# Cross-attention in a decoder layer: row maxima transposed in f32, and VectorE's queries cast moved behind the first maximum

## The chip, the cores and the metric

The kernel runs on one core of a Trainium2 chip. The metric is the time of one execution on the device, in microseconds (us), as the median of several runs. The core has five engines that work side by side, each in the order of its own instruction list: TensorE (PE: matrix products and transposes, results in PSUM), VectorE (DVE), ScalarE (ACT), GpSimd (POOL) and SyncE (SP, which here only starts DMA transfers). They wait for one another through semaphores.

## What is computed

A decoder layer for 16 sequences ("tiles" below) of 128 positions by 256 features: a gated recurrent mixer, a cross-attention over a context of 128 positions with 32 heads of 8 dimensions, and a quantised feed-forward part, each followed by a residual and a layer norm. The change is in the cross-attention:

```python
q = (x @ Wq).reshape(b, n, N_HEADS, HEAD_DIM)
k, v = jnp.split(ctx @ Wkv, 2, axis=-1)        # then reshaped to heads
q = apply_axial_rope(q, pos_map)
k = apply_axial_rope(k, ctx_pos_map)
logits = jnp.einsum('bqhd,bkhd->bhqk', q, k) * scale
w = jax.nn.softmax(logits, axis=-1)
attn = jnp.einsum('bhqk,bkhd->bqhd', w, v)
attn = attn.reshape(b, n, N_HEADS * HEAD_DIM)
return attn @ Wout + bout                      # then residual and layer norm
```

## The kernel before

**Stages.** The attention is a software pipeline over the 16 tiles. Each engine has a function `step` that is called once per turn, for 22 turns; inside it, small functions named after an operation are called with a `lag`: in turn s, `queries(0)` works on tile s, `rowmax(1, c)` on tile s-1, `maxima(2)` on tile s-2, and so on. The order in which these calls stand at the end of each `step` is written by hand, and it is the order in which the engine executes. Turns 0 to 2 are mixed with the last steps of the recurrent mixer and with the transposes of the feed-forward weights; turns 8 to 15 run as a hardware loop over four turns at a time.

**Heads in four chunks.** A turn handles the 32 heads of a tile in four chunks c = 0 to 3 of eight heads. TensorE's `logits(lag, c)` (L1048) writes the eight 128x128 score matrices of a chunk to two PSUM banks, `ps_L`, and VectorE's `rowmax(lag, c)` (L943) reduces them to 128x8 row maxima in the tile `M`. There is one `ps_L`, so the logits of a chunk wait for the maximum of the chunk before (`max_done`), and the maximum waits for its logits (`L_done`). The chunks of a tile are spread over two turns: chunks 0, 1 and 2 of tile s-1 late in turn s, and chunk 3 of it (`logits(2, 3)`, `rowmax(2, 3)`) early in turn s+1.

**The shift.** After chunk 3 the 128x32 maxima are negated and scaled to f16 by VectorE (`negate`, L952, tile `MN`), transposed by TensorE (`maxima`, L1059, to 32x128 in PSUM, `ps_m`), copied out by VectorE (`maxima`, L961, tile `MT`), and written by four small DMA transfers (`shifts`, L709) into one row of the transposed queries. The second product of queries and keys (`logitsT`, L1074, to `ps_P`) then gives scores with the maximum already subtracted, of which ScalarE takes the exponential (L864, tile `PB`), and TensorE multiplies by the values (`values`, L1090). `sums` (L1103), `heads` (L1114) and `output` (L1124) turn the result round and apply Wout.

**Queries and keys.** GpSimd rotates the queries (`rotate`, L754 to L758, result `RQ`) and the keys (result `RK`). VectorE casts each to f16 (`queries`, L930, tile `QA`; `keys`, L919, tile `KA`), and GpSimd then adds the low part (`queries_low`, L795, which waits for `q1_done` of L930; `keys_low`, L785). GpSimd's order in a turn is fixed:

```python
            keys_low(1)
            means(5)
            queries(0)
            deviation(5)
            queries_low(0)
            keys(0)
```

So the keys of tile s are rotated behind `queries_low` of tile s, and VectorE's `keys(0)` waits for them (`rk_done`). SyncE then transposes QA and KA by DMA (L730, L720).

**VectorE's small operations.** Besides the four maxima, VectorE's turn has `normal` (L997, the layer norm's last step), `reciprocal` (L970) and `heads` (L979, both for the softmax's division), `residual` (L988), and the operations above.

Of the kernel before, what the change touches and what calls it, by code (L numbers as in the profile page):

```python
# [24 lines left out]
ALU = mybir.AluOpType  # L25
# [3 lines left out]
F16 = mybir.dt.float16  # L29

P = 128
# [5 lines left out]
def wait(eng, sem, value):  # L37

    if isinstance(value, int) and value <= 0:
        return  # L40
    eng.wait_ge(sem, value)
# [454 lines left out]
SHIFT_ROW = 32768.0  # L496
# [117 lines left out]
def attention_layer(nc, ctx, res, ctx_in, B, S, D, H, HD):  # L614
# [6 lines left out]
    X1, QS, region_k, region_g, region_t, ident, ident16, K, psum, psum16, WkvS, WoutS, qcos, qsin, kcos, ksin, exp_scale = res  # L621
    DC = D // P
    R = P // 4
    NT = H // 4
    NCH = 4
# [4 lines left out]
    def sb(name, shape, dt=F32):  # L630
        return ctx.enter_context(nc.sbuf_tensor(name, shape, dt))

    def sem(name):
        return ctx.enter_context(nc.semaphore(name))
# [9 lines left out]
    nq = NT * P // 2  # L644
    QT = [region_t[:, i * nq:(i + 1) * nq].bitcast(F16).rearrange("p (n q) -> p n q", q=P) for i in range(NB)]
    KT = [sb(f"kt{i}", [P, NT, P], F16) for i in range(NB)]
    M = sb("M", [P, 4, NT]); MN = sb("MN", [P, 4, NT], F16); MT = sb("MT", [H, P], F16)
    PB = [sb(f"PB{i}", [P, 2, HC // 2, P]) for i in range(2)]
    PO = sb("PO", [P, NCH, P]); rs = sb("rs", [P, H]); AT = sb("AT", [P, H, HD]); ATT = sb("ATT", [P, DC, P])
    Y = X1; X2 = X1  # L650
# [6 lines left out]
    rq_prod = sem("rq_prod"); rq_done = sem("rq_done"); rk_prod = sem("rk_prod"); rk_done = sem("rk_done")  # L657
    q1_done = sem("q1_done"); k1_done = sem("k1_done"); q2_done = sem("q2_done"); k2_done = sem("k2_done")
    KT_in = [sem(f"KT_in{i}") for i in range(2)]; QT_in = [sem(f"QT_in{i}") for i in range(2)]
    L_done = sem("L_done"); max_done = sem("max_done"); mn_done = sem("mn_done"); mT_done = sem("mT_done")  # L660
    MT_done = sem("MT_done"); shift_in = sem("shift_in"); LT_done = sem("LT_done"); exp_done = sem("exp_done")
    pv_done = sem("pv_done"); PO_done = sem("PO_done"); poT_done = sem("poT_done"); rs_done = sem("rs_done")
    AT_done = sem("AT_done"); aT_done = sem("aT_done"); ATT_done = sem("ATT_done"); y_done = sem("y2_done")
# [2 lines left out]

    ps_L = psum[:, 0:2, :].rearrange("p b (h k) -> p b h k", k=P)
    ps_P = psum[:, 2:4, :].rearrange("p b (h k) -> p b h k", k=P)
    ps_m = psum16[0:H, 4, 0:P]
    ps_kv = psum[:, 5, :]  # L670
    ps_c = psum[:, 5, 0:P]
    ps_v = psum[:, 6, :].rearrange("p (n q) -> p n q", q=P)
# [6 lines left out]
    def col(t):  # L679
        return slice(t, t + 1) if isinstance(t, int) else bass.ds(t, 1)  # L680

    def slots(c):

        return 4 * (c // 2), 2 * (c % 2)

    def landed(t, i):

        return 16 * (t // 2 + 1) if isinstance(t, int) else (t + 2 - i) * 8
# [217 lines left out]
    def vector(dve):  # L906
        dve.wait_ge(filled, 4)

        def step(ph, *ts):
            def keys(lag):  # L910

                t = ts[lag]
                if t is None:
                    return
                i = (ph - lag) % 2
                dve.wait_ge(rk_done, t + 1)
                wait(dve, KT_in[i], landed(t - 2, i))
                ka = KA[i][:].rearrange("p h (r d) -> p h r d", d=HD)
                dve.tensor_copy(ka[:, :, 0:3:2], RK[:].rearrange("p (h d) -> p h d", d=HD).unsqueeze(2)  # L919
                                .broadcast_to([P, H, 2, HD])).then_inc(k1_done, 1)  # L920

            def queries(lag):

                t = ts[lag]
                if t is None:
                    return
                i = (ph - lag) % 2
                dve.wait_ge(rq_done, t + 1)
                wait(dve, QT_in[i], landed(t - 2, i))
                dve.tensor_copy(QA[i][:, :, 0:2 * HD].rearrange("p h (r d) -> p h r d", r=2),  # L930
                                RQ[:].rearrange("p (h d) -> p h d", d=HD).unsqueeze(2)
                                .broadcast_to([P, H, 2, HD])).then_inc(q1_done, 1)

            def rowmax(lag, c):

                t = ts[lag]
                if t is None:
                    return
                dve.wait_ge(L_done, NCH * t + c + 1)
                if c == 0:  # L940
                    wait(dve, mn_done, t)
                n, j = slots(c)
                dve.tensor_reduce(M[:, j:j + 2, n:n + 4], ps_L, AX.X, ALU.max).then_inc(max_done, 1)  # L943

            def negate(lag):

                t = ts[lag]
                if t is None:
                    return
                dve.wait_ge(max_done, NCH * t + NCH)  # L950
                wait(dve, mT_done, t)
                dve.tensor_scalar(MN[:], M[:], -1.0 / SHIFT_ROW, None, ALU.mult).then_inc(mn_done, 1)  # L952

            def maxima(lag):

                t = ts[lag]
                if t is None:
                    return
                dve.wait_ge(mT_done, t + 1)
                wait(dve, shift_in, 64 * t)  # L960
                dve.tensor_copy(MT[:], ps_m).then_inc(MT_done, 1)  # L961

            def reciprocal(lag):

                t = ts[lag]
                if t is None:
                    return
                dve.wait_ge(poT_done, t + 1)
                wait(dve, AT_done, t)
                dve.reciprocal(rs[:], ps_heads[:, :, HD]).then_inc(rs_done, 1)  # L970

            def heads(lag):

                t = ts[lag]
                if t is None:
                    return
                dve.wait_ge(rs_done, t + 1)
                wait(dve, aT_done, t)
                dve.tensor_tensor(AT[:], ps_heads[:, :, 0:HD], rs[:].unsqueeze(2).broadcast_to([P, H, HD]),  # L979
                                  ALU.mult).then_inc(AT_done, 1)  # L980

            def residual(lag):

                t = ts[lag]
                if t is None:
                    return
                dve.wait_ge(y_done, t + 1)
                dve.scalar_tensor_tensor(out=Y[:, t, :], in0=ps_y, scalar=1.0, in1=X1[:, t, :], op0=ALU.mult,  # L988
                                         op1=ALU.add, accum_out=ysum[:, col(t)]).then_inc(Y_done, 1)

            def normal(lag):

                t = ts[lag]
                if t is None:
                    return
                dve.wait_ge(rstd_done, t + 1)
                dve.tensor_scalar(X2[:, t, :], Y[:, t, :], nmean[:, col(t)], rstd[:, col(t)], ALU.add,  # L997
                                  ALU.mult).then_inc(X2_done, 1)

            normal(6)  # L1000
            reciprocal(4)
            rowmax(2, 3)
            negate(2)
            heads(4)
            maxima(2)
            queries(0)
            rowmax(1, 0)
            rowmax(1, 1)
            residual(4)
            keys(0)  # L1010
            rowmax(1, 2)
        return step

    def tensor(pe):
        def step(ph, *ts):
# [36 lines left out]
            def maxima(lag):  # L1052

                t = ts[lag]
                if t is None:
                    return
                pe.wait_ge(mn_done, t + 1)
                wait(pe, MT_done, t)
                pe.transpose(ps_m, MN[:].rearrange("p j t -> p (j t)"), ident16[:]).then_inc(mT_done, 1)  # L1059

            def logitsT(lag, c):

# [68 lines left out]
            values(3, 0)  # L1131
            logitsT(3, 2)
            maxima(2)
            heads(4)
            logits(1, 0)
# [307 lines left out]
def decoder_layer(nc, x, ctx_in, pos, Wi, Wf, Wg, Wo, gnw, Wq, Wkv, Wout, bout, w_gate, w_up, w_down, out):  # L1443
# [6 lines left out]
    with ExitStack() as ctx:  # L1450
        def sb(name, shape, dt=F32):
# [23 lines left out]
        mixer = mixer_layer(nc, ctx, (X, QS, region_w, region_g, ident, ident16, ones, K, psum, psum16, WqS, boutS,  # L1475
                                      wmean), x, (Wi, Wf, Wg, Wo), gnw, B, S, D)
        attn = attention_layer(nc, ctx, (X, QS, region_k, region_g, region_t, ident, ident16, K, psum, psum16, WkvS,
                                         WoutS, qcos, qsin, kcos, ksin, exp_scale), ctx_in, B, S, D, H, HD)
        ffw = ffn_weights(nc, ctx, (FW, region_k, region_w, ident16, ones, wmean, psum, psum16), w_gate, w_up, w_down,
# [258 lines left out]
```

## Time and profile before

| | us |
|---|---|
| three runs | 386.2, 395.8, 395.97 |
| median | 395.8 |
| the profiled execution, of which the traces are | 386.2 |
| its span from first to last instruction | 384.5 |

Busy time over the span: PE 274.7 us (71%), DVE 287.1 (75%), ACT 237.0 (62%), POOL 218.9 (57%). The mean granted clock of TensorE was 0.895 of full speed. The attention's turns take the stretch from about 125 us to 311 us; from 172 us to 277 us they follow each other at 8.5 to 9.5 us each. The share of busy time is a mean over stages with different limits; what ends a wait in one stage is read from the timeline and from the chain of work that ended last.

### The profile page before, as it was taken

The page shows a single profiled execution, that of the slowest core. Times are in us where ns is not written, and L with a number is a line of the kernel's source. Part 1 is how long each engine was busy: PE and PEld are TensorE (multiplying, and loading weights), DVE is VectorE, ACT ScalarE, POOL GpSimd, SP SyncE. Part 2 cuts the span into 40 slices and gives each one's busy share as a digit, 9 for nine tenths or more (in the row PEclk, how much of TensorE's full clock was granted, in tenths as well). Part 3 has the DMA queues.
Part 4 walks back from the last instruction along what each step waited for, and adds up shares of the span by engine and source line. Part 5 has one row for each costly group of instructions (what it writes and reads, how often), then busy time and mean ns, then how long its engine had stood idle before and what let it go on. Part 6 is the DMA issues. An engine that isn't in the chain of part 4 may idle for free.

```text
span 384.5 us, 9850 instructions
## 1 busy us (share of the span) xinstructions
PE 274.7 (71%) x3140; PEld 175.3 (46%) x3140; DVE 287.1 (75%) x643; ACT 237.0 (62%) x485; POOL 218.9 (57%) x531
## 2 busy tenths in 40 slices
PE   0262562847767167678999999999987486989862
PEld 0131342535555145445555655566554233645441
DVE  3936889996896244567888888888864449999972
ACT  4349254426666132166777777677757438999993
POOL 5301255573687785646888888778611114676673
PEclk9996568778999756699999999999989869999998
DMA  7992000000000122315443334334500000010111
GB/s 183 329 315 49 0 3 0 0 1 0 0 2 1 27 48 43 63 24 78 70 85 66 67 65 64 62 73 85 73 16 3 0 0 2 14 43 32 36 43 55
DMA packets 53042, 20.38 MB, mean 53 GB/s; under 512 B 42256, under 2 KB 52240, under 8 KB 53008
## 3 DMA queue, kind: packets, MB, share of 16 engines
q1 hardware_dynamic: 53008, 19.95, 23.6%
q8 instruction: 18, 0.29, 0.3%
q14 instruction: 16, 0.13, 0.1%
HBM read 9.32 MB, written 2.10 MB: 30 GB/s over the span
## 4 chain that ended last, share of the span: by engine, by line
PE 26%; DVE 14%; POOL 12%; issue 10%; ACT 4%; DMA 2%; SPq 1%; DVEq 1%; POOLq 0%; ACTq 0%
PE psum L1090 7%; DVE M L943 6%; PE psum L1048 4%; PE psum L1074 4%; PE psum L1032 3%; PE psum L1392 3%; PE psum L1124 2%; DVE region_q L1367 2%; ACT PB L864 1%; PE psum L1114 1%; SPq L709 1%; DMA region_t<-MT 1%; DMA kt<-KA 1%; DVE KA L919 1%; DVE fxabs L1417 1%
## 5 line engine op out<-in xcount | busy, mean ns | idle before, releaser
L943 DVE TENSOR_REDUCE M<-psum 128x8 f32<-128x1024 f32 x64 | 77.6, 1213 | 22.7 <-PE psum L1048 22.4
L864 ACT ACTIVATE PB<-psum,exp_scale 128x1024 f32<-128x1024 f32 x64 | 71.6, 1118 | 21.7 <-PE psum L1074 21.5
L1090 PE MATMUL psum<-PB,region_g 128*32 128x128 f32 x1024 | 42.9, 287 | 0.3 <-ACT PB L864 0.3
L1392 PE MATMUL psum<-FW,FXT 128*128 128x512 f16 x128 | 31.8, 393 | 7.3 <-DVE FXT L1372 5.4
L1090 PEld LDWEIGHTS psum<-PB,region_g 128*32 128x32 f32 x1024 | 24.9, 112 | 19.6 <-issue 15.7
L1048 PE MATMUL psum<-kt,region_t 32*128 32x128 f16 x512 | 26.6, 225 | 9.6 <-DVE M L943 8.1
L1074 PE MATMUL psum<-region_t,kt 32*128 32x128 f16 x512 | 25.8, 220 | 3.6 <-ACT PB L864 2.5
L1048 PEld LDWEIGHTS psum<-kt,region_t 32*128 32x128 f16 x512 | 15.1, 95 | 23.8 <-DVE M L943 14.9
L1335 ACT ACTIVATE region_q<-psum,gs 128x512 f32<-128x512 f32 x32 | 20.5, 681 | 6.6 <-PE psum L1392 6.5
L873 ACT ACTIVATE PO<-psum 128x512 f32<-128x512 f32 x16 | 9.6, 598 | 21.8 <-PE psum L1090 21.8
L1367 DVE TENSOR_TENSOR region_q<-region_q,psum 128x512 f32<-128x512 f32 x32 | 20.8, 684 | 2.9 <-ACT region_q L1335 1.6
L1392 PEld LDWEIGHTS psum<-FW,FXT 128*128 128x128 f16 x128 | 11.7, 101 | 23.7 <-issue 7.3
L1074 PEld LDWEIGHTS psum<-region_t,kt 32*128 32x128 f16 x512 | 15.6, 94 | 12.3 <-ACT PB L864 7.0
L1032 PE MATMUL psum<-WkvS,CT 128*128 128x512 f32 x32 | 19.0, 676 | 2.4 <-ACT CT L835 2.4
L382 PE MATMUL psum<-ident,U 128*128 128x128 f16 x32 | 3.8, 252 | 23.6 <-DVE U L282 17.2
L1376 DVE TENSOR_REDUCE habs<-region_q 128x1024 f32 (+1 forms) x16 | 19.5, 1216 | 0.2
L1349 ACT ACTIVATE region_q<-region_q,hq 128x1024 f16<-128x1024 f32 x16 | 18.4, 1148 | 1.8 <-POOL hq L1316 1.7
L1124 PE MATMUL psum<-WoutS,ATT 128*128 128x256 f32 x64 | 19.0, 422 | 0.5 <-ACT ATT L882 0.5
L247 ACT ACTIVATE SH<-H 128x512 f32<-128x512 f32 x8 | 5.0, 630 | 22.7 <-DVE H L340 22.7
L373 PE MATMUL psum<-WqS,X1T 128*128 128x256 f32 x64 | 18.9, 447 | 0.0
L785 POOL TENSOR_TENSOR KA<-RK,KA 128x256 f16<-128x256 f32 x16 | 10.8, 672 | 12.2 <-DVE KA L919 12.2
L795 POOL TENSOR_TENSOR QA<-RQ,QA 128x256 f16<-128x256 f32 x16 | 10.8, 672 | 12.1 <-DVE QA L930 11.7
(211 smaller groups left out, 787.5 us busy)
## 6 DMA issues: line engine op xcount, KB each, us to landing
X<-in_x_dram SPq DMA_DIRECT2D x4, 512.0 KB, 6.9
out_dram<-X SPq DMA_DIRECT2D x16, 128.0 KB, 1.7
region_k<-in_L_ffn_w_gate_dram SPq DMA_DIRECT2D x1, 1024.0 KB, 11.4
region_k<-in_L_ffn_w_up_dram SPq DMA_DIRECT2D x1, 1024.0 KB, 9.8
region_k<-in_L_ffn_w_down_dram SPq DMA_DIRECT2D x1, 1024.0 KB, 10.9
CS<-in_ctx_dram SPq DMA_DIRECT2D x16, 64.0 KB, 1.8
region_t<-MT SPq DMA_DIRECT2D x64, 2.0 KB
region_w<-in_L_attn_Wi_dram SPq DMA_DIRECT2D x1, 256.0 KB, 3.7
```

Of the source, the lines that this page charges most:

```text
L373: ins = pe.matmul(ps_y[:, k], X1T[:, k, j], WqS[:, j], start=(j == 0), stop=(j == DC - 1))
L864: act.activation(PB[c % 2][:], ps_P, ACT.Exp, scale=exp_scale[:, 0:1]).then_inc(exp_done, 1)
L943: dve.tensor_reduce(M[:, j:j + 2, n:n + 4], ps_L, AX.X, ALU.max).then_inc(max_done, 1)
L1032: pe.matmul(ps_kv, CT[:], WkvS[:], start=True, stop=True).then_inc(kv_done, 1)
L1048: ins = pe.matmul(ps_L[:, b, k], QT[i][rows, n + k], KT[i][rows, n + k], start=True, stop=True, tile_position=(R * (j + b), 0))
L1074: ins = pe.matmul(ps_P[:, b, k], KT[i][rows, n + k], QT[i][rows, n + k], start=True, stop=True, tile_position=(R * (j + b), 0))
L1090: ins = pe.matmul(ps_v[R * g:R * g + R, c], V[(ph - lag) % NB][:, h], PB[c % 2][:, g // 2, 2 * (g % 2) + e], start=(e == 0), stop=(e == 1) ...
L1124: ins = pe.matmul(ps_y, ATT[:, n], WoutS[:, n], start=(n == 0), stop=(n == DC - 1))
L1335: act.activation(SG[:, half(n)], ps_gate[n], ACT.Silu, scale=gs[:, n, col(t1_)]).then_inc(sg_done[n], 1)
L1367: dve.tensor_tensor(hh[:, half(n)], SG[:, half(n)], ps_up[n], ALU.mult).then_inc(hh_done[n], 1)
L1376: dve.tensor_reduce(habs[:, col(t1_)], hh, AX.X, ALU.max, apply_absolute_value=True).then_inc(habs_done, 1)
L1392: ins = pe.matmul(psx[n], XT[:, c], w[c][:, half(n)], start=(c == 0), stop=(c == DC - 1))
```

## The change

Four things are altered. TensorE transposes `M` itself, in f32, to an f32 `ps_m`; VectorE's `negate` (L952) and the tile `MN` are gone, and the factor is applied by the instruction that brings the transposed maxima out of PSUM. TensorE's transpose therefore waits for `max_done`, and `rowmax(1, 0)`, which overwrites `M`, for `mT_done`. In VectorE's turn, `reciprocal(4)` stands ahead of `normal(6)`. And `rowmax(1, 0)` stands ahead of `queries(0)`, which is now between the first and the second maximum.

```diff
-    M = sb("M", [P, 4, NT]); MN = sb("MN", [P, 4, NT], F16); MT = sb("MT", [H, P], F16)
+    M = sb("M", [P, 4, NT]); MT = sb("MT", [H, P], F16)
...
-    ps_m = psum16[0:H, 4, 0:P]
+    ps_m = psum[0:H, 4, 0:P]
...
                 if c == 0:
-                    wait(dve, mn_done, t)
+                    wait(dve, mT_done, t)
...
-            def negate(lag):
-
-                t = ts[lag]
-                if t is None:
-                    return
-                dve.wait_ge(max_done, NCH * t + NCH)
-                wait(dve, mT_done, t)
-                dve.tensor_scalar(MN[:], M[:], -1.0 / SHIFT_ROW, None, ALU.mult).then_inc(mn_done, 1)
-
...
-                dve.tensor_copy(MT[:], ps_m).then_inc(MT_done, 1)
+                dve.tensor_scalar(MT[:], ps_m, -1.0 / SHIFT_ROW, None, ALU.mult).then_inc(MT_done, 1)
...
+            reciprocal(4)
             normal(6)
-            reciprocal(4)
             rowmax(2, 3)
-            negate(2)
             heads(4)
             maxima(2)
+            rowmax(1, 0)
             queries(0)
-            rowmax(1, 0)
             rowmax(1, 1)
             residual(4)
             keys(0)
...
-                pe.wait_ge(mn_done, t + 1)
+                pe.wait_ge(max_done, NCH * t + NCH)
                 wait(pe, MT_done, t)
-                pe.transpose(ps_m, MN[:].rearrange("p j t -> p (j t)"), ident16[:]).then_inc(mT_done, 1)
+                pe.transpose(ps_m, M[:].rearrange("p j t -> p (j t)"), ident[:]).then_inc(mT_done, 1)
```

VectorE's list for one whole turn (the one before the hardware loop), in the kernel before: L943 is `rowmax`, in the order of chunks 3, 0, 1, 2; `X` at L997 is the layer norm's result and at L988 the residual.

```order
L997 TENSOR_SCALAR X<-X,n2mean,r2std 128x256 [waits rstd2_done]
L970 RECIPROCAL rs<-psum 128x32 [waits AT_done,poT_done]
L943 TENSOR_REDUCE M<-psum 128x2x4 [waits L_done]
L952 TENSOR_SCALAR MN<-M 128x32 [waits mT_done,max_done]
L979 TENSOR_TENSOR AT<-psum,rs 128x256 [waits aT_done,rs_done]
L961 COPY MT<-psum 32x128 [waits shift_in,mT_done]
L930 CAST QA<-RQ 128x32x16 [waits QT_in0,rq_done]
L943 TENSOR_REDUCE M<-psum 128x2x4 [waits mn_done,L_done]
L943 TENSOR_REDUCE M<-psum 128x2x4 [waits L_done]
L988 SCALAR_TENSOR_TENSOR X,y2sum<-psum,X 128x256 [waits y2_done]
L919 CAST KA<-RK 128x64x8 [waits KT_in0,rk_done]
L943 TENSOR_REDUCE M<-psum 128x2x4 [waits L_done]
```

And with the change (line numbers behind L952 are smaller by 9 on VectorE):

```order
L961 RECIPROCAL rs<-psum 128x32 [waits AT_done,poT_done]
L988 TENSOR_SCALAR X<-X,n2mean,r2std 128x256 [waits rstd2_done]
L943 TENSOR_REDUCE M<-psum 128x2x4 [waits L_done]
L970 TENSOR_TENSOR AT<-psum,rs 128x256 [waits aT_done,rs_done]
L952 TENSOR_SCALAR MT<-psum 32x128 [waits shift_in,mT_done]
L943 TENSOR_REDUCE M<-psum 128x2x4 [waits mT_done,L_done]
L930 CAST QA<-RQ 128x32x16 [waits QT_in0,rq_done]
L943 TENSOR_REDUCE M<-psum 128x2x4 [waits L_done]
L979 SCALAR_TENSOR_TENSOR X,y2sum<-psum,X 128x256 [waits y2_done]
L919 CAST KA<-RK 128x64x8 [waits KT_in0,rk_done]
L943 TENSOR_REDUCE M<-psum 128x2x4 [waits L_done]
```

The MN row is gone, the reciprocal has gone up past the layer norm, and the cast of QA has gone down past one maximum.

TensorE's list around the transpose of the maxima, in a turn at the start of the pipeline, in the kernel before:

```order
L1074 MATMUL psum<-region_t,kt 128x128 [waits exp_done]
L1074 MATMUL psum<-region_t,kt 128x128 x7
L1059 MATMUL psum<-ident,MN 32x128 [waits MT_done,mn_done]
L1048 MATMUL psum<-kt,region_t 128x128 [waits max_done,KT_in0,QT_in0]
L1048 MATMUL psum<-kt,region_t 128x128 x7
```

And with the change (line numbers smaller by 10 on TensorE):

```order
L1064 MATMUL psum<-region_t,kt 128x128 [waits exp_done]
L1064 MATMUL psum<-region_t,kt 128x128 x7
L1049 MATMUL psum<-ident,M 32x128 [waits MT_done,max_done]
L1038 MATMUL psum<-kt,region_t 128x128 [waits max_done,KT_in0,QT_in0]
L1038 MATMUL psum<-kt,region_t 128x128 x7
```

Nothing has moved here; the transpose reads M in place of MN and waits for the maximum itself. GpSimd's list is the same in both, and so are ScalarE's and SyncE's. Of GpSimd's, in both kernels, this piece follows the cast of QA on VectorE:

```order
L795 TENSOR_TENSOR QA<-RQ,QA 128x32x8 [waits q1_done]
L754 TENSOR_TENSOR rkA<-KS,kcos 128x256 [waits k2_done,K_done]
L755 TENSOR_TENSOR rkB<-KS,ksin 128x128
L756 TENSOR_TENSOR rkB<-KS,ksin 128x128
L758 TENSOR_TENSOR RK<-rkA,rkB 128x256 [waits rk_prod]
L785 TENSOR_TENSOR KA<-RK,KA 128x32x8 [waits k1_done,Q_done]
```

Nothing has moved here either: `q1_done` at its head comes from the cast of QA, and the RK at its end is what the cast of KA waits for.

## Rows read from the trace of the kernel before

**Rows 1.** Windows: busy us of PE, PEld, DVE, ACT, POOL, then PE's clock, DMA.

```profile
251.68:260.20 8.52, 8.19 (x142) 5.09 (x144) 7.53 (x14) 6.42 (x12) 7.07 (x15) 1.00 0.35 70
...
277.50:287.00 9.50, 8.42 (x143) 5.28 (x139) 6.33 (x12) 5.75 (x8) 1.07 (x4) 0.82 0.22 45
```

**Rows 2.** The chain that ended last: start us, us, what; end of one turn.

```profile
258.92 1.23 DVE M L943
...
260.20 0.40 PE psum L1048 x8
```

**Rows 3.** VectorE's timeline in one turn: start us, us; in brackets idle before, releaser.

```profile
253.54 0.30 DVE L952 TENSOR_SCALAR MN<-M 128x32 f16<-128x32 f32 x1
...
254.54 0.21 DVE L961 COPY MT<-psum 32x128 f16<-32x128 f16 x1 [0.37 <-PE psum L1059]
254.72 0.43 DVE L930 CAST QA<-RQ 128x512 f16<-128x512 f32 x1
255.15 1.23 DVE L943 TENSOR_REDUCE M<-psum 128x8 f32<-128x1024 f32 x1
256.96 1.22 DVE L943 TENSOR_REDUCE M<-psum 128x8 f32<-128x1024 f32 x1 [0.58 <-PE psum L1048]
258.15 0.42 DVE L988 SCALAR_TENSOR_TENSOR X<-psum,X 128x256 f32 x1
...
258.50 0.42 DVE L919 CAST KA<-RK 128x512 f16<-128x512 f32 x1
```

**Rows 4.** TensorE's timeline, the same turn.

```profile
251.68 0.40 PE L1048 MATMUL psum<-kt,region_t 32*128 32x128 f16 x8 [0.17 <-DVE M L943]
...
254.19 0.23 PE L1059 MATMUL psum<-ident,MN 128*32 128x128 f16 x1
254.35 0.44 PE L1114 MATMUL psum<-ident,AT 128*128 128x128 f32 x2
254.72 0.40 PE L1048 MATMUL psum<-kt,region_t 32*128 32x128 f16 x8
...
256.52 0.40 PE L1048 MATMUL psum<-kt,region_t 32*128 32x128 f16 x8
```

**Rows 5.** GpSimd's timeline, the same turn.

```profile
255.23 0.67 POOL L795 TENSOR_TENSOR QA<-RQ,QA 128x256 f16<-128x256 f32 x1
...
257.50 0.73 POOL L758 TENSOR_TENSOR RK<-rkA,rkB 128x256 f32<-128x256 f32 x1
259.00 0.68 POOL L785 TENSOR_TENSOR KA<-RK,KA 128x256 f16<-128x256 f32 x1 [0.78 <-DVE KA L919]
```

**Rows 6.** VectorE's timeline, in turn 3 and in turn 15.

```profile
165.36 1.23 DVE L943 TENSOR_REDUCE M<-psum 128x8 f32<-128x1024 f32 x1 [4.70 <-PE psum L1048]
...
167.77 0.40 DVE L930 CAST QA<-RQ 128x512 f16<-128x512 f32 x1
...
171.34 0.43 DVE L919 CAST KA<-RK 128x512 f16<-128x512 f32 x1
...
272.20 1.23 DVE L943 TENSOR_REDUCE M<-psum 128x8 f32<-128x1024 f32 x1
...
275.54 0.42 DVE L919 CAST KA<-RK 128x512 f16<-128x512 f32 x1
```

**Rows 7.** SyncE's queue, the same turn as rows 3.

```profile
258.10 1.27 SPq L730 DMA_TRANSPOSE region_t<-QA  x1
```

**Rows 8.** TensorE's timeline, behind the last turn with queries, and in the feed-forward part.

```profile
279.08 0.40 PE L1074 MATMUL psum<-region_t,kt 32*128 32x128 f16 x8 [0.64 <-ACT PB L864]
...
280.12 0.61 PE L1048 MATMUL psum<-kt,region_t 32*128 32x128 f16 x8
...
283.19 0.40 PE L1048 MATMUL psum<-kt,region_t 32*128 32x128 f16 x8
...
288.70 0.40 PE L1074 MATMUL psum<-region_t,kt 32*128 32x128 f16 x8 [0.64 <-ACT PB L864]
...
318.61 1.89 PE L1392 MATMUL psum<-FW,FXT 128*128 128x512 f16 x8 [1.21 <-issue]
```

More of the change, by code:

```diff
@@ L659, in attention_layer @@
     KT_in = [sem(f"KT_in{i}") for i in range(2)]; QT_in = [sem(f"QT_in{i}") for i in range(2)]
-    L_done = sem("L_done"); max_done = sem("max_done"); mn_done = sem("mn_done"); mT_done = sem("mT_done")
+    L_done = sem("L_done"); max_done = sem("max_done"); mT_done = sem("mT_done")
     MT_done = sem("MT_done"); shift_in = sem("shift_in"); LT_done = sem("LT_done"); exp_done = sem("exp_done")
```

## The prediction

> **What bounds the kernel now.** I read the windows of the attention's turns first. In the turn from 251.68 to 260.20 us, which is 8.52 us long, TensorE is busy for 8.19 us at its full clock of 2.4 GHz, VectorE for 7.53 and GpSimd for 7.07 [rows 1]. So nobody has much room, and TensorE has least: 0.33 us. The chain of work that ended last then says whose waits count. It goes from the third maximum on VectorE, which starts at 258.92, to the logits at 260.20 [rows 2]. Followed back through the timelines, the maximum stands behind the cast of KA (258.50), the residual (258.15) and the second maximum (256.96), which had waited 0.58 us for the logits that TensorE issued at 256.52 [rows 3, 4]. From 251.68 to there TensorE has no gap. The turn is thus a ring: TensorE for 5.3 us from logits(2, 3) to logits(1, 1), then VectorE for 3.2 us. Beside it runs a second ring that has to be read from GpSimd's timeline: cast of QA on VectorE (254.72 to 255.15), QA's low part on GpSimd at 255.23, the rotation of the keys behind it, which ends at 257.50 + 0.73 = 258.23, and the cast of KA on VectorE at 258.50 [rows 3, 5]. Its slack is 258.50 - 258.23, or 0.27 us.
>
> **The change, part by part.**
>
> *Queries cast behind the first maximum.* This is the part that decides. The first maximum cannot start sooner for it: its logits are issued at 254.72 and take 0.40, so they are there at 255.12, and the maximum starts at 255.15 already [rows 3, 4]. In the present order the cast of QA fills exactly this wait. In the new order VectorE waits there with nothing to do and the cast comes behind the maximum. A maximum holds VectorE for 258.15 - 256.96 = 1.19 us [rows 3], so the cast starts at 255.15 + 1.19 = 256.34 instead of 254.72. What is queued behind it is on GpSimd: queries_low waits for the cast, and the rotation of the keys stands behind queries_low. Turn 3 shows this chain without any slack: cast of QA at 167.77, cast of KA at 171.34, 3.57 us later [rows 6]. In the steady turn the cast takes 0.43 and not 0.40, so I take 3.60. KA's cast can then start at 256.34 + 3.60 = 259.94, where it now starts at 258.50: 1.44 us later. The residual and the second maximum lie inside that wait and don't add to it. Behind KA's cast on VectorE stands the third maximum, and for this waits logits(2, 3) of the next turn on TensorE [rows 2]; so the next turn starts 1.44 us later too, and since its first maximum hangs on TensorE's logits, the delay is paid anew each turn. In a formula: from the start of the first maximum to KA's cast there are now 275.54 - 272.20 = 3.34 us in the last such turn [rows 6] and 258.50 - 255.15 = 3.35 in this one [rows 3]; afterwards 1.19 + 3.60 = 4.79. Thirteen turns have queries, keys and a full TensorE, from turn 3 (its cast at 167.77) to turn 15 (first maximum at 272.20) [rows 6]. I take 1.42 for each, since the turns ahead of the loop have slightly larger gaps of their own: 13 x 1.42 = 18.5 us. Turns 1 and 2 I cost at nothing: they have the same chain, but behind them TensorE is busy with the mixer's products, and VectorE waits 4.70 us for it before 165.36 [rows 6]. If that cover were gone it would be 2 x 1.4 = 2.8 us more. The transfer that transposes QA is issued by SyncE at 258.10 [rows 7]; QA would be finished at 255.15 + 1.19 + 0.43 + 0.08 + 0.67 = 257.52, so that queue isn't moved. KA's transfer moves with KA, as TensorE's next turn does, and keeps its distance.
>
> *The maxima without negate.* VectorE loses one instruction that held it from 253.54 for some 0.2 us [rows 3]. Two operations later it waits 0.37 us for TensorE's transpose, which TensorE comes to at 254.19 in its own order, with no gap ahead of it [rows 3, 4]. So the 0.2 us turn into waiting: gain 0. In the first turns, where TensorE waits for MN itself, there may be a few tenths in all. The f32 copy out of PSUM does not stand in the trace. From below it is the present 0.21 (254.54), from above the 0.42 of an f32 operation that reads 128x256 from PSUM (258.15) [rows 3]. I take 0.28, as the row is half as long as in that operation and the lower row is the nearer. Even 0.42 ends at 254.96, ahead of the logits at 255.12: cost 0 on VectorE.
>
> *The f32 transpose.* One f16 transpose holds TensorE for 254.35 - 254.19 = 0.16 us; two f32 transposes hold it for 254.72 - 254.35 = 0.37, so 0.19 each [rows 4]. It lies on the ring, in TensorE's stretch without gaps. Between nothing (0.16 as now) and 0.37 - 0.16 = 0.21 more per turn, I take 0.03, by the row that it is most like: 13 x 0.03 = 0.4 us; the ends are 0 and 2.7.
>
> *Reciprocal ahead of the layer norm.* Both stand between two maxima, with the same sum. Cost 0.
>
> *TensorE's clock.* Once TensorE waits 1.4 us in every turn on top of its 0.33, it does not look as busy as it does now. Where the clock is granted in full, the four steps from one logits to the next, 254.72 to 256.52, take 1.80 us [rows 4]. In the tail turn, which has short gaps such as the 0.64 us before 279.08, the same four steps from 280.12 to 283.19 take 3.07, and the clock of that turn is 0.82: it had dropped to 1.2 GHz for about three microseconds [rows 1, 8]. One such fall costs 1.27 us. A fall behind the new gap would hit the stretch from logits(2, 3) to logits(1, 0), which is on the new ring. The same gap at 288.70 a turn later brought no fall (0.40 for eight logits), nor did 1.21 us of waiting before 318.61 in the feed-forward part, where the matmuls are long and wide [rows 8]. The new gap is over twice that of the tail, and among the same small matmuls. I take ten falls in thirteen turns: 12.7 us. The ends are none and thirteen (16.5 us).
>
> The Trainium skill, "TensorE: Matmul & The Clock Gate", section "HAM oscillation — how this bites in real kernels", speaks against that term: by it only a wait of TensorE longer than any of these gaps throttles the clock. By that rule the term would be 0 and the sum 405. The fall at 280.12, behind gaps of well under 1 us, does not agree with it, and 318.61 does [rows 8].
>
> **The sum.** 18.5 + 0.4 + 12.7 = 31.6 us on the profiled execution's own 386.2 (span 384.5): 417.8, say **418 us**. The median of the runs shown is 395.8, since two of the three took 9.6 us longer than the profiled one. I can't see in a trace what they spent it on. If it is time on the ring, the new kernel has it too, and if it is late transfers or VectorE's waits, the new gap on TensorE swallows a part; so the sum holds to +9.6.
>
> **The rivals.**
>
> *The clock stays up.* For it speaks 318.61, and 288.70; against it the fall at 280.12 [rows 8]. Everything else stays: 386.2 + 18.5 + 0.4 = 405 us. Chance 0.25. The section of the Trainium skill named above would have it so.
>
> *No new wait.* The cast of KA finds RK ready, and the shorter list of VectorE shows: then TensorE loses at most the 0.17 us that it waits for VectorE at 251.68 [rows 4], 13 x 0.17 = 2.2 us, and pays 0.4 for the transposes: 384 us, or up to 394 if it goes by the median. That needs GpSimd to finish RK by 258.50, so the chain of 3.60 us would have to be done in 258.50 - 256.34 = 2.16 us. It decides at 0.27 us of extra delay of the cast (the slack), and the change brings 1.62 (256.34 - 254.72). Against it stands the unbroken chain in turn 3 [rows 6]. For it, only that GpSimd's spans are rough. Chance 0.07; this is the case on the other side.
>
> *More than one thing late.* The clock falls in all thirteen turns and for longer, or turns 1 and 2 pay too, or the f32 transpose is at its upper end: 386.2 + 18.5 + 2.7 + 2.8 + 16.5 = 427, with the slower runs' 9.6 us up to 436. Chance 0.13.
>
> **How the numbers follow.** Forecast 418 us with 0.55; clock stays up 0.25 (405, to 415 by the median's extra); no new wait 0.07; more late 0.13. A range from 402 to 430 holds the forecast's case nearly whole, the clock rival with a little room below, and half of the upper one, about 8 in 10. A measurement of this kernel can tell about 2% from no change. Slower by over 2% (above 404) then is the forecast, the upper case and most of the clock rival, 0.88; within 2% gets 0.09 from the rest of these and the third case; faster 0.03.
>
> **What the profile after would show.** The cast of QA starts 1.2 us behind the first maximum's start, and GpSimd's QA waits for it in every turn (now it follows without a wait [rows 5]). VectorE's cast of KA waits for RK about 1.4 us. TensorE's logits(2, 3) wait 1.4 to 1.6 us for VectorE where they wait 0.17 [rows 4], and the steady turn is 9.9 us at full clock, or about 11.2 with a fall. VectorE has a wait of about 0.3 us ahead of the first maximum, where now the cast stands. The granted clock over the attention's turns tells the forecast from the clock rival: near 0.85 against 1.00. I would be wrong in kind if the cast of KA still started 3.3 us behind the first maximum; and wrong in size if falls of the clock are few or if they land behind logits(1, 0), where the new gap absorbs them.

## The result, and the profile after

| | us |
|---|---|
| before, median of 12 runs | 390.97 (386.2 to 395.97) |
| with the change, median of 12 runs | 415.85 (411.37 to 425.06) |
| ratio to before, 95% interval | 1.069 (1.063 to 1.074) |
| the profiled execution with the change, its span | 411.37, 409.6 |
| its mean granted clock of TensorE (before 0.895) | 0.854 |

Some executions of either kernel are over 1.5% slower than its fastest, at a lower granted clock; the ratios here and below leave them out, the medians and ranges do not. The change makes the kernel 6.9% slower. The two profiled executions differ by 411.37 - 386.2 = 25.2 us. Thirteen turns of the attention, from chunk 3's maximum in turn 3 to the same one in turn 16, hold nearly all of it: they take 302.57 - 165.88 = 136.69 us where they took 277.69 - 165.36 = 112.33, so 24.4 us more. From there to the end both kernels take the same within 0.3 us.

The lengths of these turns, start to start of that maximum in microseconds:

```
turn          3     4     5     6     7     8     9    10    11    12    13    14    15
before     8.06  9.42  8.89  8.81  8.45  8.76  8.44  8.68  8.94  8.54  8.52  8.51  8.31
after      9.58 13.65  9.95 12.10  9.60  9.69  9.76 11.59  9.51  9.78  9.84 12.02  9.62
```

Two things are in this row: a floor that rose by 1.2 us a turn on average, and four turns that stand 2 to 4 us above the floor.

First the floor, in the turn that answers to [rows 3 to 5]. VectorE's timeline of it (start us, us, then the operation; in brackets the idle time before it and what ended it):

```profile
254.09 0.28 DVE L952 TENSOR_SCALAR MT<-psum 32x128 f16<-32x128 f32 x1 [0.75 <-PE psum L1049]
254.54 1.23 DVE L943 TENSOR_REDUCE M<-psum 128x8 f32<-128x1024 f32 x1 [0.18 <-PE psum L1038]
255.68 0.42 DVE L930 CAST QA<-RQ 128x512 f16<-128x512 f32 x1
256.35 1.23 DVE L943 TENSOR_REDUCE M<-psum 128x8 f32<-128x1024 f32 x1 [0.25 <-PE psum L1038]
257.54 0.42 DVE L979 SCALAR_TENSOR_TENSOR X<-psum,X 128x256 f32 x1
...
259.21 0.43 DVE L919 CAST KA<-RK 128x512 f16<-128x512 f32 x1 [1.24 <-POOL RK L758]
259.55 1.22 DVE L943 TENSOR_REDUCE M<-psum 128x8 f32<-128x1024 f32 x1
```

GpSimd's timeline, the same turn:

```profile
256.18 0.67 POOL L795 TENSOR_TENSOR QA<-RQ,QA 128x256 f16<-128x256 f32 x1 [1.67 <-DVE QA L930]
...
258.45 0.73 POOL L758 TENSOR_TENSOR RK<-rkA,rkB 128x256 f32<-128x256 f32 x1
259.72 0.67 POOL L785 TENSOR_TENSOR KA<-RK,KA 128x256 f16<-128x256 f32 x1 [0.54 <-DVE KA L919]
```

And TensorE's:

```profile
251.16 0.40 PE L1038 MATMUL psum<-kt,region_t 32*128 32x128 f16 x8 [0.17 <-DVE M L943]
...
253.67 0.28 PE L1049 MATMUL psum<-ident,M 128*32 128x128 f32 x1
253.79 0.38 PE L1104 MATMUL psum<-ident,AT 128*128 128x128 f32 x2
254.11 0.40 PE L1038 MATMUL psum<-kt,region_t 32*128 32x128 f16 x8
...
260.83 0.39 PE L1038 MATMUL psum<-kt,region_t 32*128 32x128 f16 x8 [1.25 <-DVE M L943]
```

Read them in the order in which work is handed on. The first maximum starts at 254.54, the cast of QA behind it at 255.68. GpSimd has waited 1.67 us for this cast; it takes up QA's low part at 256.18, and behind it the rotation of the keys ends at 258.45 + 0.73 = 259.18. VectorE, idle for 1.24 us by then, casts KA at 259.21 and starts the third maximum at 259.55, and TensorE, idle for 1.25, gets its next logits at 260.83. In the kernel before KA's cast followed the residual without a wait [rows 3]. The chain of work that ended last shows the same hand-over: GpSimd's rotation, which is no part of [rows 2], now stands ahead of VectorE's maximum, and the maximum ahead of TensorE's logits.

```profile
258.45 0.74 POOL RK L758
...
259.55 1.23 DVE M L943
260.83 0.39 PE psum L1038 x8
```

Over the whole execution, the two groups that wait at the head and at the end of GpSimd's chain (count; busy us, mean ns of one; idle us before them and for whom). In the kernel before:

```profile
L795 POOL TENSOR_TENSOR QA<-RQ,QA 128x256 f16<-128x256 f32 x16 | 10.8, 672 | 12.1 <-DVE QA L930 11.7
...
L919 DVE CAST KA<-RK 128x512 f16<-128x512 f32 x16 | 6.8, 423 | 3.3 <-POOL RK L758 3.1
```

And with the change:

```profile
L795 POOL TENSOR_TENSOR QA<-RQ,QA 128x256 f16<-128x256 f32 x16 | 10.7, 670 | 43.2 <-DVE QA L930 43.2
...
L919 DVE CAST KA<-RK 128x512 f16<-128x512 f32 x16 | 6.8, 427 | 19.5 <-POOL RK L758 19.4
```

Now the turns above the floor, by windows (busy us of PE, PEld, DVE, ACT, POOL, then TensorE's granted clock and the DMA share):

```profile
165.00:174.80 9.80, 7.38 (x137) 4.38 (x137) 5.89 (x8) 6.00 (x9) 3.94 (x7) 0.98 0.18 37
174.80:188.60 13.80, 13.78 (x142) 8.04 (x142) 6.82 (x12) 5.55 (x8) 6.63 (x14) 0.52 0.23 45
...
198.40:210.60 12.20, 11.02 (x142) 6.42 (x142) 7.20 (x13) 6.46 (x11) 6.90 (x15) 0.73 0.25 50
239.72:251.16 11.44, 9.71 (x142) 5.85 (x143) 7.23 (x13) 6.23 (x10) 7.22 (x15) 0.85 0.28 57
251.16:260.83 9.67, 8.36 (x143) 5.10 (x144) 7.26 (x13) 6.73 (x13) 6.59 (x15) 1.00 0.44 50
```

The last line is the turn shown above: full clock, 9.67 us. The second is the longest turn, and its clock is 0.52: TensorE ran at 1.2 GHz for practically all of it, and was busy for 13.78 of 13.80 us. Its timeline shows where that began and ended:

```profile
174.81 0.60 PE L1038 MATMUL psum<-kt,region_t 32*128 32x128 f16 x8 [1.39 <-DVE M L943]
...
180.08 0.61 PE L1038 MATMUL psum<-kt,region_t 32*128 32x128 f16 x8
183.18 0.61 PE L1038 MATMUL psum<-kt,region_t 32*128 32x128 f16 x8
188.67 0.40 PE L1038 MATMUL psum<-kt,region_t 32*128 32x128 f16 x8
```

Eight logits take 0.60 us at the low level and 0.40 at the full one. The low level begins behind the new gap of 1.39 us and lasts to the end of the turn. A gap of 1.25 us ahead of 260.83 brought no fall, nor did one of 1.40 ahead of 220.28. In the turn from 239.72 the fall stands behind another wait, and not all of that turn's excess is the clock's:

```profile
244.13 0.40 PE L1038 MATMUL psum<-kt,region_t 32*128 32x128 f16 x8 [1.40 <-DMA kt<-KA]
...
245.94 0.56 PE L1038 MATMUL psum<-kt,region_t 32*128 32x128 f16 x8
```

TensorE waits 1.40 us there for the transfer that transposes KA. SyncE issued it at 239.36, as far ahead of the turn's first logits as in the two turns before, but it took 4.5 us from issue to landing, where the median of the sixteen is 3.1.

### The profile page after: what moved, and what is told of

Read it like the earlier page. It is cut to its first block, busy times and chain, and to the rows that moved or that the text cites. A ratio compares the mean times of both kernels' runs of the same rounds, so it can differ in the third digit from the quotient of the medians.

```text
span 409.6 us, 9818 instructions
## 1 busy us (share of the span) xinstructions
PE 289.3 (71%) x3140; PEld 183.3 (45%) x3140; DVE 282.2 (69%) x627; ACT 237.2 (58%) x485; POOL 216.3 (53%) x531
## 4 chain that ended last, share of the span: by engine, by line
POOL 19%; issue 18%; PE 14%; DVE 11%; ACT 5%; DMA 2%; DVEq 1%; POOLq 1%; SPq 0%; ACTq 0%
DVE M L943 4%; PE psum L1080 3%; POOL RK L758 3%; PE psum L1038 2%; PE psum L1114 2%; POOL rkA L754 2%; PE psum L1064 2%; PE psum L1382 2%; POOL rkB L756 2%; POOL rkB L755 2%; ACT junk L891 1%; ACT PB L864 1%; DVE region_q L1357 1%; POOL r2std L816 1%; POOL QA L795 1%
## 5 line engine op out<-in xcount | busy, mean ns | idle before, releaser
L943 DVE TENSOR_REDUCE M<-psum 128x8 f32<-128x1024 f32 x64 | 78.2, 1222 | 26.5 <-PE psum L1038 26.3
L1080 PE MATMUL psum<-PB,region_g 128*32 128x128 f32 x1024 | 46.0, 303 | 0.3 <-ACT PB L864 0.3
L1038 PE MATMUL psum<-kt,region_t 32*128 32x128 f16 x512 | 28.6, 238 | 21.3 <-DVE M L943 19.5
L1080 PEld LDWEIGHTS psum<-PB,region_g 128*32 128x32 f32 x1024 | 26.5, 117 | 23.2 <-issue 18.8
L1038 PEld LDWEIGHTS psum<-kt,region_t 32*128 32x128 f16 x512 | 16.2, 100 | 36.7 <-DVE M L943 25.7
L1064 PE MATMUL psum<-region_t,kt 32*128 32x128 f16 x512 | 27.5, 231 | 5.0 <-ACT PB L864 3.0
L1022 PE MATMUL psum<-WkvS,CT 128*128 128x512 f32 x32 | 21.8, 769 | 2.4 <-ACT CT L835 2.4
L1064 PEld LDWEIGHTS psum<-region_t,kt 32*128 32x128 f16 x512 | 16.7, 99 | 14.8 <-ACT PB L864 6.5
L1114 PE MATMUL psum<-WoutS,ATT 128*128 128x256 f32 x64 | 21.9, 472 | 0.5 <-ACT ATT L882 0.5
L919 DVE CAST KA<-RK 128x512 f16<-128x512 f32 x16 | 6.8, 427 | 19.5 <-POOL RK L758 19.4
```

What stands on the lines that cost most here:

```text
L1022: pe.matmul(ps_kv, CT[:], WkvS[:], start=True, stop=True).then_inc(kv_done, 1)
L1038: ins = pe.matmul(ps_L[:, b, k], QT[i][rows, n + k], KT[i][rows, n + k], start=True, stop=True, tile_position=(R * (j + b), 0))
L1064: ins = pe.matmul(ps_P[:, b, k], KT[i][rows, n + k], QT[i][rows, n + k], start=True, stop=True, tile_position=(R * (j + b), 0))
L1080: ins = pe.matmul(ps_v[R * g:R * g + R, c], V[(ph - lag) % NB][:, h], PB[c % 2][:, g // 2, 2 * (g % 2) + e], start=(e == 0), stop=(e == 1) ...
L1114: ins = pe.matmul(ps_y, ATT[:, n], WoutS[:, n], start=(n == 0), stop=(n == DC - 1))
```

## The experiments

**The cast put back.** The changed kernel with one edit on VectorE:

```diff
             maxima(2)
-            rowmax(1, 0)
             queries(0)
+            rowmax(1, 0)
```

> The changed kernel with the cast of QA put back ahead of the first maximum; all else of the change stays (f32 transpose, no negate, reciprocal first). Theory of the GpSimd chain: the whole loss is the cast's place, so this run comes out at the kernel before, ratio 0.99 to 1.005, full turns of 8.4 to 8.5 us, no wait of KA's cast for RK. Rival, that the f32 transpose, the scaled exit or the missing filler of VectorE's list cost something of their own: ratio 1.01 or more, turns above 8.7 us.

Measured: 395.42 us (389.8 to 398.38, 6 runs), ratio to the kernel before 1.010 (0.996 to 1.025). The slowdown is gone but for what this interval can't tell from nothing. Two windows of it, the first turn with all its work and a steady one:

```profile
165.00:177.92 12.92, 12.61 (x151) 7.48 (x152) 6.13 (x8) 6.16 (x9) 5.29 (x10) 0.50 0.20 37
...
251.00:259.45 8.45, 8.35 (x148) 5.03 (x144) 7.00 (x12) 6.42 (x11) 6.26 (x13) 1.00 0.33 66
```

This steady turn takes 8.45 us, and turns 12 to 15 take 8.44 to 8.58, as before the change (8.31 to 8.54). So the transpose in f32, the missing negate and the swapped reciprocal do no harm that a steady turn shows. The eleven turns from 5 on, all at full clock, sum to 96.74 us where they took 94.85; single waits for transfers are among the difference, the longest 0.95 us ahead of 250.30. In this execution the clock was also low at the start of the attention, 0.50 in the first of the two windows; the profiled execution of the kernel before has 1.00 there.

**The cast alone.** The kernel before with the opposite edit, negate and the f16 transpose kept:

```diff
             maxima(2)
-            queries(0)
             rowmax(1, 0)
+            queries(0)
             rowmax(1, 1)
```

> The kernel before with nothing but the cast of QA moved behind the first maximum. Theory of the GpSimd chain: ratio 1.06 to 1.075 like the whole change, clean turns 9.7 to 9.9 us (f16 transpose and negate kept), KA's cast waits about 1.2 us for RK. Rival, that the parts only hurt together: ratio under 1.04.

Measured: 422.32 us (416.4 to 429.92, 5 runs), ratio 1.073 (1.058 to 1.087), which overlaps the interval of the whole change. The one move of the cast makes all of the slowdown. The profiled execution is the slowest of the five, and shows the clock's part in its plainest form, two turns that follow each other:

```profile
214.78:228.73 13.95, 13.95 (x149) 8.00 (x144) 7.65 (x14) 6.59 (x12) 7.74 (x17) 0.54 0.29 58
228.73:238.51 9.78, 8.21 (x142) 5.22 (x142) 7.44 (x15) 6.35 (x11) 5.98 (x13) 0.96 0.31 45
```

They alternate like this from turn 5 on: a turn at half clock in which TensorE is busy without a gap, then a turn at full clock with the gap, behind which the clock falls again. At half clock the wait for VectorE vanishes, since TensorE is then the last.

**Keys first on GpSimd.** The changed kernel with GpSimd's chain cut at the head:

```diff
             deviation(5)
-            queries_low(0)
             keys(0)
+            queries_low(0)
```

> The changed kernel, with GpSimd's rotation of the keys put ahead of queries_low, so that it no longer stands behind the cast of QA. Theory of the GpSimd chain: the cast may stay behind the first maximum and the loss is gone, ratio 0.99 to 1.01, turns of about 8.5 us. If instead the late cast hurts by itself, through VectorE's order or through QA's transfer that gets out later: turns stay above 9 us and the ratio above 1.04.

Measured: 400.05 us (397.06 to 405.5, 6 runs), ratio 1.027 (1.017 to 1.037). Neither outcome that I had written down came: the ratio lies between them. But about six tenths of the loss is gone with VectorE's order left as the change has it, so most of the price is not the cast's place as such but the rotation of the keys queued behind it. What is late next is seen first in GpSimd's timeline, then in SyncE's queue and TensorE's timeline of a neighbouring turn:

```profile
224.51 0.61 POOL L754 TENSOR_TENSOR rkA<-KS,kcos 128x256 f32<-128x256 f32 x1 [0.83 <-ACT KS L844]
...
227.01 0.67 POOL L795 TENSOR_TENSOR QA<-RQ,QA 128x256 f16<-128x256 f32 x1
```

SyncE's queue (KA's low part on GpSimd ended at 219.22 + 0.67 = 219.89):

```profile
218.94 1.27 SPq L730 DMA_TRANSPOSE region_t<-QA  x1
220.31 1.28 SPq L720 DMA_TRANSPOSE kt<-KA  x1
```

And TensorE:

```profile
223.64 0.40 PE L1038 MATMUL psum<-kt,region_t 32*128 32x128 f16 x8 [0.30 <-DMA kt<-KA]
```

The keys' rotation now waits 0.83 us for ScalarE's copy of the keys, time that queries_low used to fill. QA is finished later, so its transfer (218.94) holds SyncE's queue until KA's can go at 220.31, though KA was ready at 219.89, and TensorE waits 0.30 us for it. So the late transfer of QA, which I had named as the other way to lose time, does cost something here. Nine of the thirteen turns take 8.6 to 9.0 us; the longest takes 12.0, with a wait of 1.86 us for KA's transfer and a granted clock of 0.86.

**The gap filled.** The changed kernel, with products that nobody reads in TensorE's gap (ahead of logits(2, 3), in turns 2 to 15). The results are the same:

```diff
+            def filler():
+
+                if ts[0] is None or ts[2] is None:
+                    return
+                pe.matmul(psum[:, 4, P:4 * P], ident[:], WkvS[:, 0:3 * P], start=True, stop=True)
+                pe.matmul(psum[:, 4, P:2 * P], ident[:], WkvS[:, 0:P], start=True, stop=True)
+
...
             context(0)
+            filler()
             logits(2, 3)
```

> The changed kernel with two matmuls of no use (128x384 and 128x128, f32, to a part of a PSUM bank that nobody reads) put into TensorE's new gap ahead of logits(2, 3), some 1.05 us together against a gap of 1.25 to 1.4. Theory that the slow turns are falls of TensorE's clock behind this gap: no slow turns in the attention, granted clock 1.00 there, profiled span 9 us below the changed kernel's 409.6, so near 401, ratio to the kernel before about 1.035. Rival, that the slow turns come from late transfers: span stays at 408 to 412, or gets longer by the filler.

Measured: 403.28 us (402.2 to 406.93, 4 runs), ratio 1.040 (1.027 to 1.053), span 400.3. TensorE's timeline of a steady turn, and the window of all these turns:

```profile
252.88 0.81 PE L1055 MATMUL psum<-WkvS,ident 128*128 128x384 f32 x2
253.53 0.39 PE L1056 MATMUL psum<-WkvS,ident 128*128 128x128 f32 x2
254.29 0.40 PE L1038 MATMUL psum<-kt,region_t 32*128 32x128 f16 x8 [0.37 <-DVE M L943]
```

```profile
165.00:290.00 125.00, 116.04 (x1872) 72.45 (x1872) 88.80 (x146) 81.09 (x137) 83.25 (x168) 1.00 0.31 59
```

The gap has shrunk from 1.25 to 0.37 us, the clock is at its full level throughout, and no turn but turn 4 (10.30, with a wait of 1.02 us for the context's transfer) stands above 9.8. The ring is as slow as ever, 9.6 to 9.8 us, since nothing in it was made shorter: useless work on the engine that waits took 409.6 - 400.3 = 9.3 us off the span of the profiled execution. The thirteen turns alone are shorter by more, 126.10 us and not 136.69, but turn 3 starts 1.4 us later.

**The cast alone, with the gap filled.** The cast moved in the kernel before, and the same two products. At full clock this leaves only the rest of the change (the transpose, negate, the reciprocal's place) between it and the run above.

> The kernel before with only the cast of QA moved behind the first maximum (negate and the f16 transpose of MN kept), and with the useless products in TensorE's gap, so that its clock stays up and the turns can be compared with those of the changed kernel with its gap filled, which are 9.65 us. The results are the same. Theory (what the rest of the change gives is on TensorE's stretch, where the f32 transpose and the two transposes behind it took 0.44 us against 0.53): clean turns of 9.72 to 9.78 us, 1 to 1.5 us more in all, span 401 to 402. Rival 1 (the f16 form is no slower, and the 0.09 was chance): 9.65. Rival 2 (the f32 transpose costs what I predicted, 0.03 a turn): 9.60 to 9.62 and a span of 400 or a little less.

Measured: 409.37 us (404.36 to 410.38, 5 runs), ratio 1.044 (1.032 to 1.056), span 402.5. The eight turns from 7 to 14 take 9.74 to 9.77 us and sum to 78.06; above they take 9.60 to 9.78 and sum to 77.41, so 0.08 us a turn less. The granted clock is 1.00 in all thirteen turns, so here too the slow turns of the cast alone are gone with the gap. The span is just outside what I expected, since turns 4 and 5 take 10.94 and 10.14 us. TensorE's rows:

```profile
258.22 0.23 PE L1059 MATMUL psum<-ident,MN 128*32 128x128 f16 x1
258.38 0.44 PE L1121 MATMUL psum<-ident,AT 128*128 128x128 f32 x2
258.75 0.40 PE L1048 MATMUL psum<-kt,region_t 32*128 32x128 f16 x8
...
265.47 0.40 PE L1048 MATMUL psum<-kt,region_t 32*128 32x128 f16 x8 [0.54 <-DVE M L943]
```

From the transpose of the maxima to the next logits are 258.75 - 258.22 = 0.53 us; with the change they are 254.11 - 253.67 = 0.44. The rest of the ring is alike: from there to the next turn's logits are 265.47 - 258.75 = 6.72 us here and 260.83 - 254.11 = 6.72 with the change. So the theory that I had put on record holds for the turns: with the cast behind the maximum, the f32 form gains 0.08 to 0.09 us a turn, on TensorE's stretch of the ring. The times of the whole kernels do not show it, as the ratios 1.044 and 1.040 overlap.

**Gaps of the kernels without the slowdown.** In the kernel before and in the changed one the longer runs have, nearly in order, the lower mean clock. For the kernel before, eleven runs beside one another went from 386.11 us at a mean clock of 0.904 to 401.97 us at 0.860. And the clock is low where the recurrent mixer ends and the attention begins, with the change (0.66) as without it (0.62). The window of the kernel before (windows, columns as above):

```profile
130.00:165.00 35.00, 21.48 (x142) 14.01 (x144) 16.13 (x32) 8.18 (x17) 21.70 (x38) 0.62 0.29 50
```

So I put products that nobody reads into TensorE's gaps there and in the tail (beside the mixer's last steps, in turns 1, 2 and 16 to 18; 16 products of 256 or 384 columns), once in the kernel with the cast put back, once in the kernel before. The core of the edit:

```diff
+            def fill(turns, cols):
+
+                if turn in turns:
+                    wait(pe, MT_done, turn - 2)
+                    pe.matmul(psum[:, 4, P:P + cols], ident[:], WkvS[:, 0:cols], start=True, stop=True)
...
             context(0)
+            fill((1,), 384)
             logits(2, 3)
...
+                    if k == 1:
+                        pe.wait_ge(banks["f"], NG)
+                        for _ in range(6):
+                            pe.matmul(psum[:, 4, P:4 * P], ident[:], WkvS[:, 0:3 * P], start=True, stop=True)
                     mixer["steps"].at(mix, M_END + 1 + k)
```

> The changed kernel with the cast of QA back ahead of the first maximum, and with useless matmuls in TensorE's gaps of the first attention turns (beside the mixer's last steps and turns 1 and 2) and of the tail (turns 16 to 18), so that the granted clock does not fall there. The results are the same; only products that nobody reads are added. Theory (the clock's falls are what is left in the kernel with the cast back, whose clean turns already take 8.5 us): the clock is at its full level from turn 3 on and the slow turns (12.0 and 10.3 us) become 8.5 to 9.4, which gives 395.4 - 5 - a few = 384 to 389 us, and the runs lie closer together than the 386 to 402 of the kernel before. Rival (the spread and the slow turns have another cause, or the added products delay TensorE as much as the clock gives back): 393 to 399, and the runs spread as before.

> The kernel before with the same useless matmuls in the same gaps, for two questions. First, whether the spread of the kernel before (386 to 402 us) is the clock's falls: theory 384 to 389 us and closer together; rival, as it was, about 393. Second, against the run with the cast back and filled: what the transpose in f32 and the missing negate are worth at full clock. By the turns' lengths seen so far the f32 transpose costs TensorE no more than the f16 one, so the two differ by less than 2 us, the f32 version being the shorter; rival: the f32 transpose costs its 0.03 to 0.2 us in each of 16 turns, 0.5 to 3 us more for the f32 version.

Measured, on one chip with the kernel before at 394.31 us (389.16 to 402.4, 11 runs): with the cast back, 385.42 us (383.12 to 387.86, 6 runs), ratio 0.982 (0.976 to 0.989); from the kernel before, 386.58 (383.33 to 389.35, 6 runs), ratio 0.988 (0.981 to 0.994). Both beat the kernel before, and the spread of 13 us over eleven runs has shrunk to 5 and 6 over six; six of those eleven would span 10.3 us on average. The two intervals overlap, so what the f32 form brings in the whole kernel (1.2 us by the medians, as much as 0.09 us in each of 13 turns) is not shown by times alone. Nor do the turns show it where the cast is in its old place: the eleven turns from 5 on take 96.17 us with the f32 form and 95.78 with the f16 one. Windows of the first one:

```profile
130.00:165.00 35.00, 26.30 (x177) 15.44 (x177) 17.17 (x32) 10.14 (x20) 22.68 (x40) 0.85 0.28 50
...
172.05:182.83 10.78, 10.54 (x143) 6.11 (x144) 6.88 (x12) 6.08 (x9) 5.50 (x12) 0.76 0.25 52
217.56:227.68 10.12, 8.38 (x150) 5.29 (x150) 7.17 (x13) 6.73 (x13) 6.87 (x15) 1.00 0.36 72
```

The clock of the early stretch is 0.85 where it was 0.62. My expectation that there would be no fall from turn 3 on missed by one: the turn at 172.05 has 0.76. The long turn at 217.56 is not the clock's; in it TensorE waits 1.32 us for KA's transfer, as it did once in the changed kernel, and again the transfer took longer to land, 4.7 us and not 3.2. What makes it longer in single turns I have not settled.

## Why the prediction was right, and where its sizes were off

*The queries cast.* The step was right in kind: the chain through GpSimd, its place, and that it is paid anew in each turn. The signs stood as named: cast 255.68 - 254.54 = 1.14 us behind the first maximum (1.2), KA's cast waiting for RK 1.24 us (1.4), logits(2, 3) waiting 1.25 (1.4 to 1.6), VectorE idle 0.18 us ahead of the first maximum (0.3), steady turn 9.67 (9.9), granted clock over the thirteen turns 0.89 (0.85). Cutting the chain at the cast removes the loss as far as times can tell, and cutting it at GpSimd about six tenths. Turns 1 and 2, which I had put at nothing, brought 0.5 us (165.88 against 165.36). The term was too large. The nine turns after that the clock left alone sum to 87.33 us, the same nine before to 76.91: 1.16 us each, where I had 1.42 and 0.03; over 13 turns 15.1 and not 18.9. From the steady turn: the chain is 1.14 + 3.53 us instead of my 1.19 + 3.60, KA's cast holds VectorE 259.55 - 259.21 = 0.34 us and not 0.42, and TensorE's stretch is shorter by the next point. The 0.42 was a misreading that the chain of the kernel before could have prevented, since 0.08 of it belongs to the residual's last step:

```profile
258.50 0.08 DVE X L988
258.58 0.34 DVE KA L919
```

A chain put together from rows of the timelines was long by 0.05 to 0.08 us in each of three places, 0.2 in all.

*The f32 transpose.* Here the step failed in sign. I had +0.03 us a turn between 0 and +0.21, by halving the time of the two transposes of AT, which stand in a row. In fact it holds TensorE for 253.79 - 253.67 = 0.12 us, the f16 one 0.16 [rows 4], and the two transposes of AT behind it go from 0.37 to 0.32. I had taken a lower bound of nothing; it had to reach below. A cause for it no run here isolates. Against the transposes of AT, from which I had its price, its operand has 32 columns and not 128; against the f16 form, there is no change of type between it and the f32 transposes behind it. The turns of the two filled kernels, 9.76 against 9.68 us, show that the gain reaches the ring when the cast is late.

*Negate, copy, reciprocal.* At nothing, as predicted: the copy of MT takes 0.28 us and waits 0.75 for TensorE ahead of it, where negate used to fill some of that wait.

*The clock.* I had ten falls of 1.27 us, 12.7 in all. There were four turns with a fall. They take 49.36 us where the same four took 35.42; less 4 x 1.16 for the floor, 9.3 us remain, 2.3 each, one wait for a transfer included. The filled gap gives nearly the same by another way: 9.3 us off the span, 10.6 off the thirteen turns. So the number of falls was put at over twice what it was in this execution, and the size of one at about half, and it is luck that the two errors cancelled in good part. I had taken the size from one fall of three microseconds in the tail [rows 8]; this one lasts up to a whole turn, since TensorE goes on being busy at the low level. The profiled execution is the fastest of the twelve and has the highest mean clock, 0.854, and the slowest has 0.811, so others probably have more or longer falls, which no trace here shows. With the cast alone they came in every second turn.

*The rival with the clock up* (405 us, 0.25) is what the filled gap made of the kernel: 403.28. In the changed kernel itself it didn't come about. The Trainium skill, "TensorE: Matmul & The Clock Gate", section "HAM oscillation — how this bites in real kernels", ties a return to the low clock to an idle wait longer than the 1.39 us that stands here ahead of a fall, the longest in its turn; the row at 174.81 does not agree with that. That an engine kept busy keeps its clock, the filled gap bears out, with 1.00 from 165 to 290 us.

*The rival without a new wait* fell: the delay of the cast was far beyond the slack of 0.27 us. The upper rival fell too. The predicted 418 stands against 411.4 for the profiled execution, and the surplus of both terms is 18.9 + 12.7 - 24.4 = 7.2 us against the profile. That 418 is so near the median of 415.85 is in part luck: I had added 31.6 us, where the medians differ by 24.9, to the fastest execution of the kernel before, which lies 4.8 us below its median of 390.97.

*The spread of the kernel before*, which I could not see in one trace, is by what the runs show in good part the clock's: the times follow the mean clock, and the spread shrinks from 13 to 5 or 6 us when some of TensorE's gaps are filled. Where the clock falls in its slower executions, no run here shows.

## What to carry to other kernels

Before moving a small operation later on one engine, look at what is queued behind its consumer on the next engine, here a rotation that a third operation waits for; the slack of that longer chain (0.27 us) and not of the operation itself decides. Where an engine near its limit gets a new gap, count two costs, the gap and the clock behind it, and where the gap can't be removed, cheap products in it can give the second one back. If the runs of a kernel spread by some per cent, set their times against their granted clock before explaining the spread by anything else.

## What the runs showed that I had not expected

- TensorE can stay at half clock while it is busy without a gap: 13.78 of 13.80 us at 0.52, and 13.95 of 13.95 at 0.54.
- Slow and full turns can alternate, 13.7 to 13.95 us and 9.8 to 10.2: half clock closes the gap, full clock opens it again, and with the gap filled the slow turns are gone.
- An f32 transpose of a 128x32 tile holds TensorE for 0.12 us, the f16 one with an f32 transpose behind it 0.16.
- Filling gaps with 16 useless products took 1.2% off the kernel before and brought the kernel with the cast put back from a ratio of 1.010 to 0.982, with their critical work left alone.
